# Attention and feed-forward layer on eight cores: attention steps re-staggered, statistics in two phases, weight tiles dealt unevenly to the slots

**Profile.** One profiled execution on the slowest core, in us unless ns is written; L12 is line 12 of the kernel. 1 busy time (PEld: TensorE's weight loads), 2 busy tenths in 40 slices (PEclk: granted clock), 3 DMA queues, 4 the chain that ended last, 5 costly groups with the idle time before them and its releaser, 6 DMA issues.

```text
span 3846.2 us, 56936 instructions; the slowest of 8 cores (3833.3 to 3846.2 us)
## 1 busy us (share of the span) xinstructions
PE 3407.3 (89%) x19764; PEld 1609.3 (42%) x19764; DVE 2534.9 (66%) x2886; ACT 1921.0 (50%) x2385; POOL 119.2 (3%) x232
## 2 busy tenths in 40 slices
PE   6777777788888999899999998999999999999996
PEld 4555532233333444344444443344444444444443
DVE  6877875667677677888888778888888713112002
ACT  6777754445455455566565554566565422222100
POOL 1111100000000000000000000000000000000000
PEclk9888889999999999999999999999999999999998
DMA  9999999998889544544444444444444456445444
GB/s 117 114 114 115 124 159 164 165 170 168 166 169 163 156 132 148 153 127 127 122 128 125 136 133 153 148 126 126 124 121 131 139 168 197 152 151 152 152 148 143
DMA packets 161033, 550.72 MB, mean 143 GB/s; under 512 B 17208, under 2 KB 17232, under 8 KB 160624
## 3 DMA queue, kind: packets, MB, share of 16 engines
q1 hardware_dynamic: 128016, 436.34, 38.2%
q0 software_dynamic: 32736, 110.73, 24.2%
HBM read 632.50 MB, written 125.83 MB: 197 GB/s over the span
## 4 chain that ended last, share of the span: by engine, by line
PE 43%; DVE 17%; issue 16%; DMA 13%; ACT 9%; DVEq 0%; ACTq 0%; POOL 0%; SPq 0%; POOLq 0%
PE fps L372 22%; PE fps L352 16%; DMA w_sb<-wc 13%; DVE es_sb L684 7%; DVE zs_sb L695 3%; ACT e_sb L507 3%; DVE zs_sb L692 3%; ACT es_sb L623 2%; ACT m_sb L521 1%; PE cps L416 1%; PE fps L432 1%; ACT gated_sb L623 1%; PE sps L471 1%; DVE xn_sb L769 1%; PE qps L447 1%
## 5 line engine op out<-in xcount | busy, mean ns | idle before, releaser
L352 PE MATMUL fps<-xn_sb,w_sb 128*128 128x512 bf16 x8192 | 1878.6, 389 | 229.1 <-DMA w_sb<-wc 133.7
L352 PEld LDWEIGHTS fps<-xn_sb,w_sb 128*128 128x128 bf16 x8192 | 799.4, 100 | 1230.0 <-issue 361.9
L623 ACT ACTIVATE es_sb<-es_sb 128x4096 bf16<-128x4096 bf16 x238 | 860.2, 3614 | 263.2 <-DVE es_sb L684 262.7
L372 PE MATMUL fps<-gated_sb,w_sb 128*128 128x512 bf16 x4096 | 909.2, 380 | 22.4 <-DMA w_sb<-wc 18.4
L372 PEld LDWEIGHTS fps<-gated_sb,w_sb 128*128 128x128 bf16 x4096 | 395.8, 98 | 497.4 <-issue 36.3
L714 DVE TENSOR_TENSOR es_sb<-es_sb,u_sb 128x4096 bf16<-128x4096 bf16 x238 | 545.5, 2292 | 25.6 <-DVE u_sb L710 1.1
L684 DVE TENSOR_TENSOR es_sb<-q_sb,kd_sb 128x4096 bf16<-128x4096 bf16 x238 | 543.7, 2285 | 8.3 <-PE cps L416 7.1
L725 DVE TENSOR_TENSOR m_sb<-m_sb,fps 128x512 bf16<-128x512 bf16 x256 | 175.4, 685 | 544.1 <-ACT m_sb L521 544.0
L507 ACT ACTIVATE e_sb<-fps 128x512 f32<-128x512 f32 x256 | 150.7, 589 | 494.9 <-PE fps L352 494.8
L695 DVE TENSOR_TENSOR zs_sb<-zs_sb 128x1024 bf16<-128x1024 bf16 x561 | 263.4, 470 | 60.8 <-DVE zs_sb L695 3.2
L507 ACT ACTIVATE rz_sb<-zf_sb 128x128 bf16<-128x128 bf16 x187 | 57.4, 307 | 429.4 <-DVE zf_sb L699 429.3
(11 more groups left out here) (71 smaller groups left out, 1772.4 us busy)
## 6 DMA issues: line engine op xcount, KB each, us to landing
w_sb<-wc SPq DMA_DIRECT2D x768, 512.0 KB, 3.8
wc<-wgH POOLq DMA_DIRECT2D x64, 512.0 KB, 20.6
wc<-wuH POOLq DMA_DIRECT2D x64, 512.0 KB, 20.2
wc<-wdH POOLq DMA_DIRECT2D x64, 512.0 KB, 25.2
yT<-gated_sb SPq DMA_DIRECT2D x16, 1024.0 KB, 7.1
xs_sb<-xH POOLq DMA_DIRECT2D x32, 256.0 KB, 7.7
x2w<-xs_sb SPq DMA_DIRECT2D x32, 256.0 KB, 4.8
gated_sb<-x2w SPq DMA_DIRECT2D x4, 2048.0 KB, 10.4
```

Source lines behind the costliest of these rows:

```text
L352: mm = t.matmul(out=fps[(i + 2) % 4].ap(), lhsT=w_sb[n % RING].ap()[:, ft * 128:(ft + 1) * 128], rhs=xn2_sb[w % 2].ap()[:, ft * W:(ft + 1) ...
L372: mm = t.matmul(out=fps[2 + dt % 2].ap(), lhsT=w_sb[n % RING].ap()[:, sh * 128:(sh + 1) * 128], rhs=gated[:, h * W:(h + 1) * W], start=(h ...
L623: a.activation(out=es, in_=es, func=AF.Exp, scale=0.125).then_inc(sem["exp_done"], 1)
```

**Timings so far.**

| | kernel before |
|---|---|
| median of the runs | 3849.77 us |
| the profiled execution, its time | 3848.11 us |
| its span, slowest core | 3846.2 us (cores 3833.3 to 3846.2) |
| TensorE busy | 3407.3 us, 89% |
| VectorE busy | 2534.9 us, 66% |
| ScalarE busy | 1921.0 us, 50% |
| mean granted TensorE clock | 0.957 |
| TensorE waiting for weight loads, gate and up | 133.7 us |

**Computes.**

```python
def reference(x, Wqkv, bqkv, Wout, bout, w_gate, w_up, w_down):   # x: 4 x 4096 x 2048
    x = x + layernorm(attn(layernorm(x)))
    x = x + layernorm(ffn(layernorm(x)))
    return x

def attn(x):                       # within one token: 32 chunks of 64
    xc = x.reshape(N, Ls, 32, 64)
    q, k, v = split(einsum('nlck,cki->nlci', xc, Wqkv) + bqkv, 3)
    scores = einsum('nlcd,nled->nldce', q, k) / 8
    a = softmax(scores, axis=-1)
    ctx = einsum('nldcm,nlcd->nldm', a, v)
    return einsum('nlck,ko->nlco', ctx.transpose(0, 1, 3, 2), Wout) + bout

def ffn(x):                        # 2048 -> 8192 -> 2048
    return (silu(x @ w_gate.T) * (x @ w_up.T)) @ w_down.T
```

**Change tried.** Scores of step g+1 are computed in step g; they were computed in step g itself, in front of its exp. Weighing is done two steps after the scores' step before step 69, one step after from there, as before, but now ahead of the next scores. The context of a step is taken in the second step after it, at the head of TensorE's slot once the windows run. The three layer norms of a subchunk, which each had a chain of squares, sums, variance, inverse root and shift over two steps, are taken in two phases: A holds norm 3 of subchunk c and norm 1 of subchunk c+3 side by side, B norm 2 of c; their parts lie over six of the eight steps. A window's 128 gate and up tiles are dealt to 39 slots and the 64 down tiles to 25 (before: three to every slot). The windows start at slot 71. The order of casts and x loads on GpSimd is by a slot number: cast n at n/1.1 - 10 up to n = 89, then at 73 + (n - 90)/1.6. Finishing a window is in 8 parts instead of 4. The code has a way to cast tiles straight into the ring, but with `PRECAST = 192` and `UNSTORED = 0` no tile takes it.

```diff
-G0 = 70
+G0 = 71
+GU_SLOTS = 39
+FINISH_IN = {2: (0,), 3: (1, 2), 4: (3, 4), 5: (5, 6), 6: (7,)}
+PRECAST = 192
+UNSTORED = 0
...
+def first_group(m):
+    if m <= GU_SLOTS:
+        return m * GU // GU_SLOTS
+    return GU + (m - GU_SLOTS) * (GRP - GU) // (WSLOTS - GU_SLOTS)
...
-    return [] if w is None else [(p, w, 3 * m + p) for p in range(3)]
+    return [] if w is None else [(i - first_group(m), w, i) for i in range(first_group(m), first_group(m + 1))]
...
-def context_in(g):
-    return g + 3 if g < G1 else g + 2
...
+def parts_of(kind, c):
+    if kind == "B":
+        return [(2, c, 0)]
+    return [(ln, d, at) for ln, d, at in ((1, c + 3, 0), (3, c, 1)) if 0 <= d < NS]
...
-def casts_before(s):
-    return 29 + 10.5 * (s - 5) if s <= 11 else 108 + 13.8 * (s - 12)
...
 def pool_order():
+    order = []
+    for s in range(XR, NS):
+        order.append((8 * s - 22, "x", s))
+    for n in range(PRECAST):
+        order.append((n / 1.1 - 10 if n < 90 else G0 + 2 + (n - 90) / 1.6, "cast", n))
...
@@ tensor @@
             for g in range(FIRST, END):
                 s, k = divmod(g, STEPS)
+                if g - 1 >= G1 and 0 <= g - 2 < NG:
+                    context(g - 2)
                 for p, w, i in groups_of(g):
                     if p == 0:
                         ffn(w, i)
-                for n in steps_in(context_in, g):
-                    context(n)
+                stats_in(g)
                 if 0 <= g - 1 < G1:
                     sum_z(g - 1)
+                if g - 1 < G1 and 0 <= g - 2:
+                    context(g - 2)
                 if 0 <= s + 1 < NS:
                     qkv(s + 1, k)
                 for p, w, i in groups_of(g):
-                    if p == 1:
-                        ffn(w, i)
-                for ln in (3, 2, 1):
-                    c = ln_subchunk(ln, s)
-                    if k == LNK[ln] and c is not None:
-                        stats(ln, c)
-                for p, w, i in groups_of(g):
-                    if p == 2:
+                    if p >= 1:
                         ffn(w, i)
@@ scalar @@
-                if G1 <= g - 1 < NG:
-                    inv_z(g - 1)
                 if 0 <= g < NG:
                     exp(g)
-                if 0 <= g - 1 < G1:
+                if 0 <= g - 1 < NG:
                     inv_z(g - 1)
+                c = subchunk(g, 1)
+                if c is not None and c >= 0:
+                    attn_out(c)
+                for kind, k1, k2 in (("A", 2, 3), ("B", 5, 6)):
+                    c = subchunk(g, k1)
+                    if c is not None and (kind, c) in phase:
+                        mean_sq(kind, c)
+                    c = subchunk(g, k2)
+                    if c is not None and (kind, c) in phase:
+                        rstd(kind, c)
...
@@ vector @@
+            def normalise_in(g):
+                for kind, k in (("A", 2), ("B", 5)):
+                    c = subchunk(g, k)
+                    if c is not None and (kind, c) in phase:
+                        variance(kind, c)
+                for kind, k in (("A", 3), ("B", 6)):
+                    c = subchunk(g, k)
+                    if c is not None and (kind, c) in phase:
+                        shift(kind, c)
+                for kind, ln, k in (("A", 3, 3), ("A", 1, 4), ("B", 2, 6)):
...
             for g in range(FIRST, END):
                 w, m = divmod(g - G0, WSLOTS)
                 if G1 <= g - 1 < NG:
                     sum_z(g - 1)
-                if 0 <= g < NG:
-                    scores(g)
-                for ln in (3, 2, 1):
-                    c = ln_subchunk(ln, s)
-                    if k == LNK[ln] + 1 and c is not None:
-                        variance(ln, c)
-                if 1 <= w <= NW and m == 1:
-                    variance4(w - 1)
                 for p, ww, i in groups_of(g - 1):
                     if i < GU and i % 2 == 1 and p >= 1:
                         up_half(ww, i)
-                    elif i < GU and i % 2 == 0 and p == 2:
+                    elif i < GU and i % 2 == 0 and p >= 2:
                         gate_half(ww, i)
-                for n in steps_in(weighed_in, g):
-                    weigh(n)
+                if 1 <= w <= NW and m == 1:
+                    variance4(w - 1)
+                if 0 <= g - 2 < G1:
+                    weigh(g - 2)
+                if 0 <= g + 1 < NG:
+                    scores(g + 1)
+                if G1 <= g - 1 < NG:
+                    weigh(g - 1)
...
-                for ln in (3, 2, 1):
-                    c = ln_subchunk(ln, s)
-                    if k == LNK[ln] + 1 and c is not None:
-                        normalise(ln, c)
+                normalise_in(g)
```

More of the change, by code:

```diff
@@ L34 @@
 WSLOTS = GRP // 3
+GU_SLOTS = 39
 FIRST = -2 * STEPS
-END = G0 + NW * WSLOTS + 7
+END = G0 + NW * WSLOTS + 13
 RING = 5
@@ L56, in window_slot @@
     return (g - G0) // WSLOTS, (g - G0) % WSLOTS
+def first_group(m):
+    if m <= GU_SLOTS:
+        return m * GU // GU_SLOTS
+    return GU + (m - GU_SLOTS) * (GRP - GU) // (WSLOTS - GU_SLOTS)
 def groups_of(g):
     w, m = window_slot(g)
-    return [] if w is None else [(p, w, 3 * m + p) for p in range(3)]
+    return [] if w is None else [(i - first_group(m), w, i) for i in range(first_group(m), first_group(m + 1))]
 def weighed_in(g):
     return g + 2 if g < G1 else g + 1
-def context_in(g):
-    return g + 3 if g < G1 else g + 2
 def steps_in(slot_of, g):
-    return [n for n in (g - 3, g - 2, g - 1) if 0 <= n < NG and slot_of(n) == g]
+    return [n for n in (g - 2, g - 1) if 0 <= n < NG and slot_of(n) == g]
 def es_buffer(g):
@@ new lines, in columns_of, with stat_order, subchunk @@
+def columns_of(kind, c):
+    at = [p[2] for p in parts_of(kind, c)]
+    return at[0], at[-1] + 1
+def stat_order():
+    phase = {}
+    part = {}
+    for c in range(-3, NS):
+        for kind in ("A", "B"):
+            if kind == "A" or c >= 0:
+                phase[kind, c] = len(phase)
+                for ln, d, _ in parts_of(kind, c):
+                    part[ln, d] = len(part)
+    return phase, part
+def subchunk(g, k):
+    s, at = divmod(g, STEPS)
+    return s - 1 if at == k and s - 1 >= -3 and s - 1 < NS else None
@@ new lines, in direct, with stored, casts_into, arrival @@
+def direct(w, i):
+    return i >= PRECAST if w == 0 else w == 1 and i >= GRP - UNSTORED
+def stored(w, i):
+    return direct(w, i) and (w == 1 or i < GRP - UNSTORED)
+def casts_into(n):
+    return sum(direct(*divmod(t, GRP)) for t in range(n % RING, n + 1, RING))
+def arrival(n):
+    b = n % RING
+    if direct(*divmod(n, GRP)):
+        return f"w_cast{b}", 16 * casts_into(n)
+    return f"w_in{b}", 16 * (n // RING + 1 - casts_into(n))
+def store_count(n):
+    return sum(stored(*divmod(t, GRP)) for t in range(n % RING, n, RING))
@@ L127, in build_program @@
+def pool_order():
+    order = []
[3 more added lines that the diff above has]
+        order.append((n / 1.1 - 10 if n < 90 else G0 + 2 + (n - 90) / 1.6, "cast", n))
+    for g in range(G0, G0 + 2 * WSLOTS):
+        for _, w, i in groups_of(g):
+            if direct(w, i):
+                order.append((g - 1, "direct", GRP * w + i))
+    return [(kind, n) for _, kind, n in sorted(order)]
 def build_program():
@@ L226, in build_program @@
         sem[f"w_in{i}"] = nc.alloc_semaphore(f"w_in{i}")
+        sem[f"w_cast{i}"] = nc.alloc_semaphore(f"w_cast{i}")
+        sem[f"w_out{i}"] = nc.alloc_semaphore(f"w_out{i}")
     for i in range(CAST_SEMS):
         sem[f"cast{i}"] = nc.alloc_semaphore(f"cast{i}")
-    use = stat_uses()
+    phase, part = stat_order()
     prev_user = es_users()
@@ L263, in _ @@
                     continue
+                if kind == "direct":
+                    b = n % RING
+                    p.wait_ge(sem["ffn_mm"], n - RING + 1)
+                    if store_count(n):
+                        p.wait_ge(sem[f"w_out{b}"], 16 * store_count(n))
+                    p.dma_start(out=w_sb[b].ap(), in_=w_source(n % GRP)).then_inc(sem[f"w_cast{b}"], 16)
+                    continue
                 b = n % CAST_SEMS
@@ L269, in _ @@
             for b in range(CAST_SEMS):
-                p.wait_ge(sem[f"cast{b}"], 16 * (GRP // CAST_SEMS))
+                p.wait_ge(sem[f"cast{b}"], 16 * len(range(b, PRECAST, CAST_SEMS)))
             for b in range(XR):
                 p.wait_ge(sem[f"x_in{b}"], 16 * len(range(b, NS, XR)))
+            for b in range(RING):
+                last = GRP * NW - 1 - (GRP * NW - 1 - b) % RING
+                p.wait_ge(sem[f"w_cast{b}"], 16 * casts_into(last))
         @block.sync
@@ L277, in load_w, with store_w @@
                 b = n % RING
-                i = n % GRP
+                w, i = divmod(n, GRP)
                 if n >= RING:
                     s.wait_ge(sem["ffn_mm"], n - RING + 1)
-                if n < GRP:
+                if store_count(n):
```

(105 more changed lines are left out.)

82 lines of the change are left out of this document (27 added, 55 removed).

**Estimate beforehand.** VectorE waits bound the attention alone, DMA window 0, late products windows 1 and 2; the last window is untouched. 3850 - 95 (to window 0's end, attention's 45 included) - 45 (windows 1 and 2) = 3710 us, range 3640 to 3800.

**Effect.** Run time went down by 3.1%.

The kernel after takes 3729.64 us (median of 4 runs, 3726.28 to 4017.66); the ratio to the kernel before is 0.9692, 95% interval 0.9669 to 0.9716. That is about 120 us less, and faster by over 2%.

A forecast was written before the change was run, and what follows sets the result against it.

The forecast's parts named there:

- Windows 1 and 2, predicted 45 us less: Under windows 1 and 2: even deal of 39 and 25 slots and exp not behind scores take back 45 us.
- some 115 us of TensorE's idle time: Under windows 1 and 2: TensorE idle about 7%, waiting for gate and up products returned late behind the attention.
- The uneven deal: Windows 1 and 2: dealing 39 and 25 slots, counted with exp no longer behind scores in the 45 us taken back.
- The attention alone, predicted 45 us less: Stretch to 497 us: statistics spread and scores ready early, VectorE nearly bounds 71 steps at some 5.8 us, 45 us less.
- The 97 us of waits for statistics: Attention alone: part of VectorE's idle time, waits for statistics ScalarE returns, to shrink by a step between statistic and use.
- Window 0, predicted to end at 1385 us: DMA-bound, some 1340 us of work stays; end not much under 1330 us; 1385 expected, 95 us less including attention's 45.
- how full the engines would be kept: Up to window 0's end: DMA engines nearly full, but not to the end, hence 1385 us, not 1330.
- a brake's part: Window 0: paced casts, with x loads that wait for steps, keep the DMA engines from being full to the end.
- its strongest case against itself: Late casts hold window 0's end, late products cost TensorE 1 us in 128 slots: 3850 us or more; no separate chance.

**Why the prediction was right, and which of its steps were not.**

It said 3710 us, 3640 to 3800; 3729.64 us was measured. The direction and the range hold. The terms do not: two were too large and one too small, and they nearly cancel. That the sum came within 20 us is in part luck.

**The main cause.** With the scores of step g+1 computed in step g as the only edit to the kernel before, the kernel took 3766 us (ratio 0.9774), 87 us of the change's 120. Before, exp waited for its scores 59 us in one window's gate and up part, and TensorE 43 us for gated products; with the lead exp found them ready and TensorE waited 12 us. Moving the products ahead of the scores without the lead made the kernel 2.1% slower, and putting the scores back into their own step in the changed kernel, where exp stands ahead of the last inverse on ScalarE, made it 9% slower than the kernel before. Both orders of the changed kernel, products first on VectorE and exp first on ScalarE, stand on that lead. Exp's place was not changed by itself. But all of the change except the lead and the deal of tiles is worth only 6 us in windows 1 and 2: the changed kernel with three tiles in every slot took 1591 us for them on cores of like clock, and the lead alone 1597.

**Windows 1 and 2, predicted 45 us less.** The mechanism was right, exp no longer behind scores, and the term was mis-sized: they lost 80 us (1667 to 1584 us by the first matmuls). The prediction took back 45 of some 115 us of TensorE's idle time; measured, the idle time was 100 us and 34 were left, so 66 came back. The other 17 us are busy time, in the main because a wait of TensorE costs more than itself when the clock falls with it. Before, at 1909 us:

```profile
1905.56 3.62 PE L352 MATMUL fps<-xn_sb,w_sb 128*128 128x512 bf16 x16
1911.50 8.62 PE L352 MATMUL fps<-xn_sb,w_sb 128*128 128x512 bf16 x32 [2.33 <-DVE gated_sb L736]
```

Sixteen matmuls took 3.62 us at 2.4 GHz; behind a wait of 2.33 us for a gated product 32 took 8.62 us. The granted clock was 0.52 over the first 3.3 us of these and 1.00 behind. In window 1's gate and up part it was 0.97 before and 0.99 after. (The Trainium skill, "TensorE: Matmul & The Clock Gate", section "HAM oscillation — how this bites in real kernels", has this cost: waits between bursts of matmuls throttle the clock, and the next burst runs at half rate. The trace agrees: behind that wait the weight loads came 0.43 us apart.) The lead alone gave 70 of the 80 us. The uneven deal, which the prediction counted in, is worth some 12 us of the whole: with three tiles a slot the changed kernel had the ratio 0.9724 for 0.9692, and 7 us more in windows 1 and 2 on cores of like clock.

**The attention alone, predicted 45 us less, by the statistics and the lead of the scores.** Window 0 starts 10 us sooner. This step failed in its size, and of its two causes the statistics were none. The 97 us of waits for statistics were real rows, but they were set beside the idle time of another stretch: some 32 of them lie before 100 us, and between 100 and 500 us VectorE was idle for 78 us in all. With the chain of the statistics put back into one slot the changed kernel took 3735 us, as good as unchanged. The 46 us of waits for the inverse root fell to 1 us by the lead of the scores alone. Some 54 us of waits for the mean square stayed there and the time fell all the same; that VectorE would otherwise have waited for something else is likely and was not shown. The lead alone does give the 45 us (window 0 at 445 us). The rest of the change takes 35 of them back: with the context product moved back to the third step before step 70 TensorE's wait for weighed scores fell from 80 to 50 us and window 0 started at 460 us. What the other 15 us are was not isolated; the start at slot 71 is one more step of 6 us.

**Window 0, predicted to end at 1385 us.** It ended at 1435 us. That DMA work bounds it was right in the main: an earlier start is given back (the lead alone, 45 us sooner in, 10 us sooner out; context moved, 20 us sooner in, none sooner out), and with 64 of the 192 casts left out (their loads read another tile, so that only the casting is missing) window 0 came down from 955 to 885 us. The work itself was conserved as the prediction had it: share times length up to the end of window 0 is 99 + 388 + 667 + 165, some 1320 us before, and 99 + 384 + 550 + 277, some 1310 us after. What failed is how full the engines would be kept. The share is 0.86 to 0.88 in window 0, and its time is 955 us where full engines would have taken some 830.

**The casts' order.** The prediction gave the pacing only a brake's part, and its strongest case against itself was that the last casts, let out late, would hold the window's end. They do come late: the down part of window 0 grew from 285 to 315 us, with 35 us of waits for weight tiles for 18. But the gate and up part shrank by more, from 700 to 640 us. The order does this by itself: with the old one in the changed kernel the parts took 700 and 290 us, the time was 3798 us, and on a core of like clock window 0 took 50 us more. The likely reason is that loads no longer stand behind casts that nothing needs yet: on that core a weight load issued in the gate and up part landed after 15.2 us in the median, and after 25.2 us with the old order. A DMA share of 0.98 was not a sign of the best use of the engines.

**What the parts add up to.** 87 us for the lead, some 50 for the casts' order and some 12 for the deal are more than the 120 measured. In windows 1 and 2 they add: 70 by the lead alone and 7 by the deal, of 80. Ahead of window 1 they do not: the lead alone gave 10 us and the casts' order some 50, where 40 were measured. With the old casts' order the changed kernel started window 1 at 1480 us, later than the lead alone did (1465 us), so the rest of the change gives back there what the lead had won. Which part of the rest does it was not isolated.

**What to carry to other kernels.**

Where one engine feeds another in every step, compute the input a step ahead before reordering anything else: here products first was 2.1% slower without that lead, and the whole change without it 9% slower. Price a wait by what ends last, not by its own row: spreading the chain of the statistics, the remedy for 97 us of waits, was worth nothing, and TensorE's wait for products cost more than its own length. In a stretch that DMA bounds, an earlier start is given back, and an order that holds back transfers nobody needs yet can beat a fuller queue.

**What the runs showed of the hardware.**

A weight load of 512 KB that took 3.8 us in the median of the whole execution took 23.3 us from issue to landing while the casts ran (median, 0 to 1300 us, kernel before), on the same number of bytes. The attention alone went no slower beside full DMA engines: with a third of the casts left out the share fell from 1.01 to 0.39 and window 0 began at 485 us for 480. And cores drift apart where DMA bounds: in one execution of the kernel after, window 1 started at 1410 us on core 1 and at 1435 us on core 5, while windows 1 and 2 took 1585 us on both; in the kernel before the early cores were 2, 5 and 7.
